# Inverse roots in nine instructions, and the layers' factor and shift applied by ScalarE behind the transposes

### Which function is being tuned?

```python
def _ln(x, g, b):
    m = x.mean(-1, keepdims=True)
    v = x.var(-1, keepdims=True)
    return (x - m) / jnp.sqrt(v + EPS) * g + b
h = jax.nn.relu(_ln(_gat(x, W1, asrc1, adst1, b1, src, dst), g1, be1))
h = jax.nn.relu(_ln(_gat(h, W2, asrc2, adst2, b2, src, dst), g2, be2))
return h @ Wo + bo
```

### What was edited?

`inverse_root` loses two of its eleven instructions: the seed is made from the variance's bits by one multiply-add (factor -0.5) instead of a shift and a multiply-add, and half the variance times the root is made by one instruction instead of two. The two attention layers lose the two VectorE instructions that multiplied a normed set by the factor and added the shift. As the features lie on the partitions behind the transpose, ScalarE's Relu takes the factor and the shift as its scale and bias, one number per partition. These 64 numbers each are loaded one to a partition, where before they were spread over all partitions; the count of loads is the same.

```diff
 def inverse_root(v, then, var, pair, tmp):
-    v.tensor_scalar(scaled, var, 0.5, None, ALU.mult)
-    then(v.tensor_scalar(tmp.bitcast(i32), var.bitcast(i32), 1, None, ALU.arith_shift_right))
-    then(v.tensor_scalar(root.bitcast(i32), tmp.bitcast(i32), -1.0, float(0x5F3759DF) - 2.0 ** 31, ALU.mult, ALU.add))
-    then(v.tensor_tensor(scaled, scaled, root, ALU.mult))
+    then(v.tensor_scalar(root.bitcast(i32), var.bitcast(i32), -0.5, float(0x5F3759DF) - 2.0 ** 31, ALU.mult, ALU.add))
+    then(v.scalar_tensor_tensor(scaled, var, 0.5, root, ALU.mult, ALU.mult))
...
-        pairs = [(t.params[:, i, j, :], spread(d[f"L1_gnn_{m}{n}"], HID)) for i, n in enumerate("12") for j, m in enumerate(("b", "g", "be"))]
+        pairs = [(t.params[:, i, :], spread(d[f"L1_gnn_b{n}"], HID)) for i, n in enumerate("12")]
+        pairs += [(t.gains[:, i, j:j + 1], d[f"L1_gnn_{m}{n}"].rearrange("(p o) -> p o", o=1)) for i, n in enumerate("12") for j, m in enumerate(("g", "be"))]
...
-        c.nc.scalar.activation(t.turned_x[:, i % 2, 0:m], t.pt[0:HID, 0:m], ACT.Relu).then_inc(self.copied, 1)
+        c.nc.scalar.activation(t.turned_x[:, i % 2, 0:m], t.pt[0:HID, 0:m], ACT.Relu, bias=t.gains[:, layer.number, 1:2], scale=t.gains[:, layer.number, 0:1]).then_inc(self.copied, 1)
...
         def norm(i):
             blocks = SETS[i]
-            at = t.hidden[:, blocks[0]:blocks[-1] + 1, 0:HID]
-            gain, shift = (t.params[:, self.number, j, :].rearrange("p (o f) -> p o f", o=1).to_broadcast([P, len(blocks), HID]) for j in (1, 2))
-            then(norm_set(c, then, t.norm, blocks, lambda b: t.hidden[:, b, 0:HID]))
-            then(v.tensor_tensor(at, at, gain, ALU.mult))
-            v.tensor_tensor(at, at, shift, ALU.add).then_inc(self.normed, 1)
+            norm_set(c, then, t.norm, blocks, lambda b: t.hidden[:, b, 0:HID]).then_inc(self.normed, 1)
```

More of the change, by code:

```diff
@@ L1619, in __init__ @@
         self.shared = c.sem("t_shared")
-        self.params = sb("params", [P, 2, 3, HID])
+        self.params, self.gains = sb("params", [P, 2, HID]), sb("gains", [HID, 2, 2])
         self.wo, self.bo = sb("wo", [HID, D]), sb("bo", [P, D])
@@ L1852, in act @@
             act.wait_ge(self.done, SETS[i - 2][-1] + 1)
-        c.nc.scalar.activation(t.turned_x[0:HID, i % 2, 0:m], t.pt[0:HID, 0:m], ACT.Relu).then_inc(self.copied, 1)
+        c.nc.scalar.activation(t.turned_x[0:HID, i % 2, 0:m], t.pt[0:HID, 0:m], ACT.Relu, bias=t.gains[:, layer.number, 1:2], scale=t.gains[:, layer.number, 0:1]).then_inc(self.copied, 1)
         for b in blocks:
@@ L2048 @@
 REL_PARTS = [(0, 4), (4, NREL), (NREL, NREL + 1)]
-NORM_STEPS = 12
+NORM_STEPS = 11
 def triples_of(b):
@@ L2410, in close @@
             then(v.tensor_reduce(hid, own.rearrange("p (h f) -> p f h", h=HEADS), AX, ALU.add))
-            then(v.scalar_tensor_tensor(hid, hid, 1.0 / HEADS, t.params[:, self.number, 0, :], ALU.mult, ALU.add))
+            then(v.scalar_tensor_tensor(hid, hid, 1.0 / HEADS, t.params[:, self.number, :], ALU.mult, ALU.add))
         def norm(i):
             blocks = SETS[i]
-            at = t.hidden[:, blocks[0]:blocks[-1] + 1, 0:HID]
-            gain, shift = (t.params[:, self.number, j, :].rearrange("p (o f) -> p o f", o=1).to_broadcast([P, len(blocks), HID]) for j in (1, 2))
-            then(norm_set(c, then, t.norm, blocks, lambda b: t.hidden[:, b, 0:HID]))
-            then(v.tensor_tensor(at, at, gain, ALU.mult))
-            v.tensor_tensor(at, at, shift, ALU.add).then_inc(self.normed, 1)
+            norm_set(c, then, t.norm, blocks, lambda b: t.hidden[:, b, 0:HID]).then_inc(self.normed, 1)
         make_hots(0)
```

### What does the profiler show before the change?

One profiled execution on the slowest core, in us unless ns is written; L12 is line 12 of the kernel. 1 busy time (PEld: TensorE's weight loads), 2 busy tenths in 40 slices (PEclk: granted clock), 3 DMA queues, 4 the chain that ended last, 5 costly groups with the idle time before them and its releaser, 6 DMA issues.

```text
span 3373.5 us, 42846 instructions
## 1 busy us (share of the span) xinstructions
PE 2122.9 (63%) x14275; PEld 1837.1 (54%) x14276; DVE 2171.8 (64%) x5824; ACT 1245.3 (37%) x1339; POOL 1821.5 (54%) x1791
## 2 busy tenths in 40 slices
PE   2875999999999255666546666652333343555455
PEld 1554999999998244444434444432333333554444
DVE  7997777767768177666747888873433335555555
ACT  1986667666765223333233333320000002222222
POOL 3333222222221377777477777727777776777771
PEclk7987999999999577777767777776666666666667
DMA  2100000000000444444255555422222223444441
GB/s 63 24 1 1 0 0 0 0 0 0 0 0 15 149 129 140 139 139 135 78 153 154 145 145 148 138 88 53 59 59 58 59 61 117 132 132 132 133 123 38
DMA packets 133665, 264.99 MB, mean 79 GB/s; under 512 B 33930, under 2 KB 77558, under 8 KB 133446
## 3 DMA queue, kind: packets, MB, share of 16 engines
q0 software_dynamic: 72208, 188.45, 20.6%
q1 hardware_dynamic: 24614, 50.78, 4.7%
q10 hardware_dynamic: 36692, 23.93, 2.2%
HBM read 235.41 MB, written 27.85 MB: 78 GB/s over the span
## 4 chain that ended last, share of the span: by engine, by line
POOL 32%; DVE 13%; issue 12%; PE 8%; DMA 2%; ACT 1%; ACTq 1%; POOLq 0%; DVEq 0%
POOL t_rows L2190 12%; POOL t_rows L2611 11%; POOL t_rows L2945 9%; DVE t_rows L2390 3%; PE t_sum_ps L2298 2%; DVE t_own L1978 2%; DVE t_onehot L2117 1%; PE t_product_ps L1924 1%; ACTq L1821 1%; PE t_sum_ps L3005 1%; PE t_sum_ps L2632 1%; DMA t_rows<-kv_table_b,t_src 0%; PE t_small_ps L2984 0%; DVE t_stage L3029 0%; DVE t_so_far L2361 0%
## 5 line engine op out<-in xcount | busy, mean ns | idle before, releaser
L2190 POOL DMA_INDIRECT t_rows<-gat_table,t_src x806 | 770.9, 956 | 354.1 <-issue 242.5
L1238 PE MATMUL hop_ps<-parts,wide 128*128 128x256 f32 x5900 | 713.8, 284 | 4.0 <-DVE parts L1334 2.8
L1238 PEld LDWEIGHTS hop_ps<-parts,wide 128*128 128x128 f32 x5900 | 711.2, 192 | 6.0 <-issue 3.5
L1289 ACT CAST wide<-counts 128x3200 fp32r<-128x3200 fp8e4 x177 | 506.2, 2863 | 230.9 <-PE hop_ps L1238 211.3
L2298 PE MATMUL t_sum_ps<-t_rows,t_onehot 128*128 128x264 f32 x1660 | 468.9, 451 | 101.7 <-DVE t_rows L2390 101.7
L2611 POOL DMA_INDIRECT t_rows<-rel_table_b,t_rel x403 | 385.0, 955 | 181.0 <-issue 180.1
L1299 POOL CAST wide<-counts 128x3200 fp32r<-128x3200 fp8e4 x59 | 168.7, 2859 | 580.7 <-PE hop_ps L1238 564.6
L2298 PEld LDWEIGHTS t_sum_ps<-t_rows,t_onehot 128*128 128x128 f32 x1660 | 372.1, 228 | 182.3 <-issue 104.8
L2945 POOL DMA_INDIRECT t_rows<-kv_table_b,t_src x403 | 384.1, 953 | 137.1 <-issue 120.9
L2632 PE MATMUL t_sum_ps<-t_rows,t_onehot 128*128 128x128 f32 x830 | 147.2, 360 | 295.1 <-DMA t_rows<-rel_table_b,t_rel 295.1
L2632 PEld LDWEIGHTS t_sum_ps<-t_rows,t_onehot 128*128 128x128 f32 x830 | 143.0, 272 | 303.9 <-issue 301.3
(11 more groups left out here) (452 smaller groups left out, 3332.0 us busy)
## 6 DMA issues: line engine op xcount, KB each, us to landing
t_dst_wide<-dst_row SPq DMA_DIRECT2D x72, 544.0 KB, 4.1
t_rows<-gat_table,t_src POOLq DMA_INDIRECT x806, 2.9
rel_table_b<-t_stage ACTq DMA_DIRECT2D x25, 512.0 KB, 3.3
t_rows<-rel_table_b,t_rel POOLq DMA_INDIRECT x403, 2.5
t_rows<-kv_table_b,t_src POOLq DMA_INDIRECT x403, 2.8
gat_table<-t_own ACTq DMA_DIRECT2D x10, 520.0 KB, 5.2
kv_table_b<-t_fresh ACTq DMA_DIRECT2D x5, 512.0 KB, 2.9
out<-x SPq DMA_DIRECT2D x6, 256.0 KB
```

The costliest lines, as they stand in the source:

```text
L1238: last = nc.tensor.matmul(ps[bank][0:columns.shape[-1], 0:2 * D], columns[:, k, :], parts[old][:, k, :], start=(k == 0), stop=(k == NB - 1))
L1289: nc.scalar.copy(wide[b % B][:, :, :], column(b)).then_inc(widened, 1)
L2190: c.nc.gpsimd.indirect_dma_start(t.rows[:, slot(k), 0:FW], None, self.table, bass.IndirectOffsetOnAxis(ap=t.src[:, k:k + 1], axis=0)).then ...
```

### How long did it take before?

| | before |
|---|---|
| time, median of 3 runs (lowest to highest) | 3375.05 us (3374.46 to 3377.92) |
| the profiled execution: time, span | 3375.13 us, 3373.5 us |
| VectorE busy | 2171.8 us (64%) |
| TensorE busy | 2122.9 us (63%) |
| GpSimd busy | 1821.5 us (54%) |
| ScalarE busy | 1245.3 us (37%) |
| the chain that ended last, by engine | POOL 32%, DVE 13%, issue 12%, PE 8% |

### Faster or slower?

| | before | changed |
|---|---|---|
| time, median (lowest to highest, 4 runs each) | 3376.34 us (3374.46 to 3377.92) | 3353.32 us (3351.00 to 3354.76) |
| the profiled execution: time, span | 3375.13 us, 3373.5 us | 3351.00 us, 3349.4 us |

The account below looks back on a forecast made before the run. GpSimd's gathers were taken to bound the first layer up to 1580 us, VectorE's norms to be on the second's chain. Savings of 8.7 (second layer), 3.1 (first layer's tail) and 1.3 made about 13 us: 3362 us, range 3357 to 3369.

Parts of the forecast that it names:

- The main cause: Second attention layer: VectorE's norms are on the chain, so VectorE work saved there shortens the kernel, 1.4 us a set.
- the norms behind the hops: End of the hops: the prediction's sum holds no term for these norms.
- Together about 13 us: Whole kernel: sum of the savings in second layer, first layer's tail, relations and last block, giving 3362 us.
- the second layer's term: Second attention layer: factor and shift plus shorter roots, over all sets, save 8.7 us together.
- priced it at nothing: ScalarE's Relu in the attention layers: taking a scale and a bias per partition was claimed to cost nothing.
- factor and shift, priced at 0.9 a set: Second attention layer: taking factor and shift off VectorE saves 0.9 us for a set of four blocks.
- The first layer's tail: First layer, behind the last gathers: three sets of four, two and three blocks save 1.2 + 0.9 + 1.0 = 3.1 us.
- The relations and the last block: Behind the relations one shorter root and in the last block four save 1.3 us.
- GpSimd's room in the second layer: Second layer: GpSimd waits 25.8 us for sums, so it has room when VectorE gets faster by 1.4 us a set.
- The rival by which the loads of one number per partition hold up the first layer: Early first layer: late loads stall VectorE and gathers, losing about 20 us: 3382 us; slower by over 0.2% given 0.04.

### Why was the prediction wrong in size?

The forecast was 3362 us, 13 us faster, with a range of 3357 to 3369; the kernel took 3353.32, 23 less than the 3376.34 measured beside it.

- **The main cause was forecast and holds.** VectorE's links of the second attention layer are on the chain, and a shorter chain there shortens the kernel: in one set there are 1.03 us between the last norm operation's start and the transposes in place of 2.07 (1895.60 to 1897.67), and 0.40 us for the head of each root in place of 0.67. The layer took 574.29 us in place of 587.87, and 10.2 of these 13.6 us are VectorE's. Either half shortens the kernel alone: with only the shorter root it gained 14.0 us, with only factor and shift moved to ScalarE 6.6.
- **The first step that failed: the norms behind the hops were left out of the sum.** "Together about 13 us" priced VectorE's links in the two layers, behind the relations and in the last block, and put the six norms at the end of the hops at nothing, without a reason. VectorE is the last to end there: behind the last hop product's start it needed 8.84 us to its last operation, and 5.87 with the shorter root in these norms alone, a change which by itself brought 3373.74 down to 3369.72 us. Counted from the start of GpSimd's last cast the stage ends 3.4 us earlier. About 1.7 of them are the six roots; 1.8 are VectorE operations that a cast of GpSimd holds up, as with the shorter root the casts meet other operations (in one of them 2.91 us for an operation that takes 0.29 has become 2.15 for one that takes 0.35). The Trainium skill, page "SBUF — State Buffer", section "SBUF: two separate sides", says that VectorE and GpSimd share a pair of SBUF ports as an exclusive lock, for VectorE operations with two SBUF inputs or in a mode that uses both ports: whichever starts first has the pair for its whole instruction, and the other is blocked. The trace agrees: the held operation of 2.91 us started 0.03 us behind the cast and ended 0.08 behind it, and operations that read one input from PSUM ran through a cast in their usual 0.35 us.
- **The second step that failed: the second layer's term, 8.7 us, measured 13.6.** It counted VectorE's instructions and took TensorE's and ScalarE's links as unchanged. Added up by engine, the chain through this layer went from 313.0 to 302.8 us on VectorE (10.2 less), from 119.4 to 114.7 on TensorE (4.7 less) and from 20.0 to 21.2 on ScalarE (1.3 more). TensorE's part is its clock where it can be followed: the five products with Wo behind the Relu took 9.33 us before and 6.46 after, 2.9 less, as most of them now run before TensorE's granted clock falls from 2.4 to 1.2 GHz; four other products ahead of the last set's transposes took 2.00 us in place of 3.69 (clock 1.00 and 0.54); and the products of the set of two blocks went the other way, 1.23 in place of 0.72 (0.50 and 1.00). That the clock there costs time is shown by a kernel in which nothing was taken away and ten products were added to TensorE's wait in each set but the last: it gained 4.8 us (0.7 to 7), and the five products took 7.6 us.

  ScalarE's part is the Relu. With scale and bias per partition it takes 0.77 us, 0.18 more, seven times in this layer (1.3 us); the forecast priced it at nothing. The Trainium skill, page "ScalarE: Activation LUTs", section "What ACT_TABLE_LOAD costs", gives about 93 ns for each per-partition operand of such an instruction; two make 186 ns, an estimate, and the medians of the traces (591 and 774 ns) differ by 183. On VectorE 10.2 us stand against the 8.7 forecast. About 0.7 of the difference is factor and shift, priced at 0.9 a set where the transposes come 1.04 earlier in the set above; the rest has no shown cause.
- **The first layer's tail, priced at 3.1 us, is not resolved.** The whole layer took 2.1 us less in the trace, but kernels without any change in this layer took between 590.4 and 592.6 us. In the changed kernel's trace the chain is GpSimd's gathers up to 1612 us, where before the gathers ended at 1576 and the work of VectorE and TensorE followed, so the first of the three sets of the tail no longer counts there. One line of the chain of waits of the changed kernel, 1576 to 1613 us, shows it:

```profile
by line: POOL t_rows L2189 74.3%; issue 23.9%; DMA t_rows<-gat_table,t_src 7.5%
```

- **The relations and the last block, priced at 1.3 us, were 3.2 in the trace.** This is not resolved either: with the shorter root in the layers alone, and nothing changed in these two stages, they took 2.2 us less than before.
- **GpSimd's room in the second layer was judged rightly**: its waits for sums went from 25.8 us to 14.4 and did not run out. The rival by which the loads of one number per partition hold up the first layer did not occur: the layer took 589.43 us, 591.50 before.
- **Variation.** 1.8 us of the trace's 24.1 lie ahead of the first changed instruction, which stands in the last hop. In the edge counts (80 to 295 us) TensorE's granted clock was 0.93 in the changed kernel's trace and 0.90 before, and both values occur in experiments with and without the shorter root; the change does not set it.

What stays open: what decides in a given set whether the clock falls ahead of the products. In the kernel with the added products it had fallen in a set with 1.41 us of idle time right ahead of the transposes, and had not in one with 1.87. The Trainium skill, page "TensorE: Matmul & The Clock Gate", section "What's actually happening", says that the clock has these two levels only and follows how busy the array was. The two levels are in the windows here (0.50 and 1.00); by that page, the values between them would be windows that hold both. These runs speak against the idle stretch right ahead being enough to forecast the level.

### What carries over to other kernels?

Where a chain alternates between a vector engine and TensorE, price an instruction taken from VectorE by the chain's next TensorE link too: look at the granted clock in the stretch where TensorE comes back from its wait, and count what half the clock costs there. For a helper that many stages call, list all its call sites and ask of each stage's last microseconds which engine has the backlog; a stage that is TensorE's for 740 us can end as VectorE's. And a VectorE operation that is held through a cast of GpSimd costs what the cast has left to run, so a chain made shorter can gain or lose by where the casts meet it. A scale and a bias per partition are cheap on ScalarE and not free: read them as 0.18 us for each instruction on the chain.

### What had not been expected of the hardware

Ten products of the identity with itself, added in TensorE's wait for each set's norm, made the kernel before faster: 3369.97 us against 3374.81. And six chained roots shortened by 0.28 us each moved the end of a stage by 3.4 us, as VectorE met GpSimd's casts at other instructions.
